# Attention of a two-layer decoder: copies between SBUF rows by DMA instead of by matmul, and an order of its own for each engine

### What is the reference?

```python
def _L0_attn_ref(hidden_states, W_qkv, b_qkv, W_dense, b_dense):   # [8, 512, 256], 16 heads of 16
    qkv = hidden_states @ W_qkv + b_qkv
    ...
    scores = jnp.einsum('bhqd,bhkd->bhqk', q, k) * scale
    scores = scores + causal
    attn = jax.nn.softmax(scores, axis=-1)
    out = jnp.einsum('bhqk,bhkd->bhqd', attn, v)
    ...
    return out @ W_dense + b_dense

x = _layernorm(x + _L0_attn_ref(...))      # a0
x = _layernorm(x + _L0_ffn_ref(...))       # f0
x = _layernorm(x + _L1_attn_ref(...))      # a1: 16 query heads share 4 key heads, no bias
x = _layernorm(x + _L1_ffn_ref(...))       # f1
```

### Which lines change?

The matmuls with `spread`, their evictions and `spread` itself go. The rows of a stack are interleaved (row 4d+r instead of 16r+d), the stacks are set to zero once at the start of a phase, the row of ones is written once, and for each batch SyncE issues 24 DMAs from `pk` to the stacks (12 of q, 12 of k) and one that clears the shift rows. A group's shift row goes in with 2 DMAs instead of 4. `attention_steps` takes the engine, and side work runs on ScalarE, VectorE and SyncE one or two slots behind TensorE. The transposes of `attn` and the output projection write to the `work` banks, not to `misc`. The residual is loaded at slot 2 of the next batch, and the norm's steps move from slots 14 to 29 to slots 22 to 31.

```diff
@@ attention_steps
+FRONT_SLOTS = {("turn_x", 0): 1, ("turn_x", 1): 2, ("project", 0): 5, ("project", 1): 6, ("project", 2): 9,
+               ("project", 3): 10, ("project_v", 0): 24, ("project_v", 1): 36}
+BACK_SLOTS = {("turn_attn", 0): 12, ("turn_attn", 1): 15, ("dense", 0): 18, ("dense", 1): 20}
+MOVE_SLOTS = {9: ("q", 0), 10: ("q", 1), 12: ("k", 0), 13: ("k", 1), 17: ("q", 2), 18: ("k", 2), 20: ("q", 3), 21: ("k", 3)}
+LAGS = {"tensor": {"turn_x": 0, "project": 0, "project_v": 0, "turn_attn": 0, "dense": 0, "values": 0, "shift": 0,
+                   "turn_out": 0},
+        "scalar": {"turn_x": 1, "project": 1, "turn_attn": 1, "values": 2, "shift": 1},
+        "vector": {"turn_x": 2, "project": 2, "project_v": 1, "turn_attn": 2, "dense": 1, "turn_out": 1},
+        "sync": {"shift": 2},
+        "gpsimd": {}}
...
@@ first_steps
-        if units < LEAD and last_stack < i:
-            steps.append(("rowmax", *divmod(units, GROUP_UNITS)))
-            units += 1
...
+        if step[0] == "project_v":
+            for _ in range(4):
+                steps.append(("rowmax", *divmod(units, GROUP_UNITS)))
+                units += 1
@@ SyncE
-                for j in range(GH):
-                    row = j // 2 * HALF + SHIFT_ROW
-                    sp.dma_start(q_stack[par][row:row + 1, 2 * g + j % 2, :].bitcast(F32),
-                                 shift[j:j + 1, :].bitcast(F32)).then_inc(shift_in, 16)
+                for a in range(2):
+                    row = a * HALF + SHIFT_ROW
+                    sp.dma_start(q_stack[par][row:row + 1, 2 * g:2 * g + 2, :].bitcast(F32),
+                                 shift[2 * a:2 * a + 2, :].bitcast(F32)).then_inc(shift_in, 16)
+            def move_part(eng, par, t, stack, first, r, part):
+                tiles = stack.shape[1] // 4
+                eng.dma_start(stack[r::PARTS, t::4, :].bitcast(F32),
+                              pk[part][2 * HD * t:2 * HD * (t + 1), first:first + tiles, :].bitcast(F32)
+                              ).then_inc(stack_in[t // 2], 16)
...
+                for r, part in enumerate((0, 0, 1) if which == "q" else (0, 1, 0)):
...
+            for which, t in (("q", 0), ("k", 0), ("q", 1), ("k", 1), ("q", 2), ("k", 2), ("q", 3), ("k", 3)):
+                move_stack(first_uses, 0, which, t)
             move_shift(0, 0, 0)
@@ ScalarE
-                if what == "stack_q":
-                    act.wait_ge(stack_psum, m * (QS + KS) + (stack_number[step] + 1))
-                    nc.scalar.activation(q_stack[par][:, i, :], work[bank][:], ACT.Copy).then_inc(work_read[bank], 1)
-                if what == "stack_k":
...
@@ TensorE
-                if what in ("stack_q", "stack_k"):
-                    kind, tile = (0, i // 4) if what == "stack_q" else (2, 2 + i // 4)
-                    if i % 4 == 0:
-                        put_away(m, ("project", tile))
-                    bank = take(m, step)
-                    nc.tensor.matmul(bank[:], k.spread[:, kind, i % 4, :], pk[0][:, tile, :], start=True, stop=False)
-                    nc.tensor.matmul(bank[:], k.spread[:, kind + 1, i % 4, :], pk[1][:, tile, :], start=False,
-                                     stop=True).then_inc(stack_psum, 1)
...
             def stacks_ready(m, g):
-                last = use["stack_k", (g + 1) * k_group - 1]
-                for at in (last - 1, last):
-                    put_away(m, front_steps[at])
+                if g < 2:
+                    pe.wait_ge(stack_in[g], (m + 1) * ((MOVES + 1 - g) * 16))
```

More of the change, by code:

```diff
@@ L24 @@
 HALF = P // 2
-SHIFT_ROW = 3 * HD
+PARTS = 4
+SHIFT_ROW = PARTS - 1
 UNITS = 5
@@ new lines, in attention_steps @@
+def attention_steps(who, has_prev, has_next, front):
+    lags = LAGS[who]
+    side = []
+    for g in range(NG):
+        base = g * GROUP_UNITS
+        if g > 0 or has_prev:
+            side.append((base + VALUES_AT, ("values", g - 1)))
+            side.append((base + TURN_AT, ("turn_out", g - 1)))
+        if g + 1 < NG or has_next:
+            side.append((base + SHIFT_AT, ("shift", g + 1)))
+    if has_next:
+        side += [(FRONT_SLOTS[step], step) for step in front]
+    if has_prev:
+        side += [(slot, step) for step, slot in BACK_SLOTS.items()]
+    side.sort(key=lambda entry: entry[0])
@@ L203, in attention_steps @@
     steps = []
-    for slot in range(NG * GROUP_UNITS):
+    for slot in range(SLOTS):
         g, u = divmod(slot, GROUP_UNITS)
-        steps.append(("probs", g, u))
+        if who != "vector":
+            steps.append(("probs", g, u))
         ahead, unit = divmod(slot + LEAD, GROUP_UNITS)
-        if ahead < NG or has_next:
+        if who in ("tensor", "vector") and (ahead < NG or has_next):
             steps.append(("rowmax", ahead, unit))
[L210 to L225, removed]
@@ new lines, in attention_steps @@
+        steps += [step for at, step in side if step[0] in lags and at + lags[step[0]] == slot]
+        if who == "vector" and has_prev:
+            steps += NORM_SLOTS.get(slot, [])
+        if who == "gpsimd" and has_prev:
+            steps += {9: [("bias",)], 25: [("aggregate",)]}.get(slot, [])
+        if who == "sync":
+            if has_prev and slot == 2:
+                steps.append(("residual",))
+            if has_next and slot in MOVE_SLOTS:
+                steps.append(("move", *MOVE_SLOTS[slot]))
+            if has_prev and slot == 32:
+                steps.append(("store",))
@@ L226, in attention_steps @@
     return steps
 def first_steps(front):
-    k_group = sum(step[0] == "stack_k" for step in front) // NG
     steps, units = [], 0
-    for i, step in enumerate(front):
+    for step in front:
         steps.append(step)
-        g = units // GROUP_UNITS
-        last_stack = front.index(("stack_k", (g + 1) * k_group - 1))
-        if units < LEAD and last_stack < i:
-            steps.append(("rowmax", *divmod(units, GROUP_UNITS)))
-            units += 1
-            if units == GROUP_UNITS + 1:
-                steps.append(("shift", 0))
+        if step[0] == "project_v":
+            for _ in range(4):
+                steps.append(("rowmax", *divmod(units, GROUP_UNITS)))
+                units += 1
@@ L264, in attention_phase, with uses, bank_base, work_uses @@
     VN = NKV
-    q_group, k_group = QS // NG, KS // NG
     front_steps = [("turn_x", c) for c in range(HC)] + [("project", u) for u in range(NPK)]
-    for g in range(NG):
-        front_steps += [("stack_q", g * q_group + i) for i in range(q_group)]
-        front_steps += [("stack_k", g * k_group + i) for i in range(k_group)]
     front_steps += [("project_v", i) for i in range(VP)]
[L272 to L280, removed]
+    back_steps = [("turn_attn", c) for c in range(HC)] + [("dense", i) for i in range(TT // 2)]
+    bank_of = {step: i % 2 for steps in (front_steps, back_steps) for i, step in enumerate(steps)}
+    MOVES = 2 * (PARTS - 1) * 2
+    ONES_MOVES = 2 * (KS * S) // (TT * kv_heads * 2 * HD)
+    def uses(bank, steps):
+        return sum(bank_of[step] == bank for step in steps)
+    def bank_base(n, bank):
+        front, back = uses(bank, front_steps), uses(bank, back_steps)
+        if isinstance(n, int) and n == 0:
+            return front
+        return n * (front + back) + (front - back)
+    def work_uses(n, has_prev, has_next):
+        before = {}
+        counts = [bank_base(n, 0), bank_base(n, 1)]
+        for step in attention_steps("tensor", has_prev, has_next, front_steps):
+            if step in bank_of:
+                bank = bank_of[step]
+                before[step] = (bank, counts[bank])
+                counts[bank] = counts[bank] + 1
+        return before
+    first_uses = {step: (bank_of[step], i // 2) for i, step in enumerate(front_steps)}
+    last_uses = {step: (bank_of[step], (B - 1) * (uses(bank_of[step], front_steps) + uses(bank_of[step], back_steps))
+                        + uses(bank_of[step], front_steps) + i // 2) for i, step in enumerate(back_steps)}
     ctx = ExitStack()
@@ L338, in attention_phase @@
         pk_hi = sem("pk_hi")
-        stack_psum = sem("stack_psum")
+        q_blank = sem("q_blank")
+        k_blank = sem("k_blank")
+        k_ones = sem("k_ones")
+        stack_in = [sem("stack_in0"), sem("stack_in1")]
         v_psum = sem("v_psum")
@@ new lines, in move_part, with move_stack @@
+            def move_part(eng, par, t, stack, first, r, part):
[3 more added lines that the diff above has]
+                              ).then_inc(stack_in[t // 2], 16)
+            def move_stack(where, par, which, t):
+                if t == 0:
+                    counts = []
+                    for tile in ((0, 1) if which == "q" else range(2, NPK)):
+                        bank, before = where["project", tile]
+                        counts.append((bank, before + 1 if isinstance(before, int) else sp.compute_val(before + 1)))
+                    for bank, count in counts:
```

(120 more changed lines are left out.)

101 lines of the change are left out of this document (39 added, 62 removed).

### Where does the old version spend its time?

One profiled execution on the slowest core, in us unless ns is written; L12 is line 12 of the kernel. 1 busy time (PEld: TensorE's weight loads), 2 busy tenths in 40 slices (PEclk: granted clock), 3 DMA queues, 4 the chain that ended last, 5 costly groups with the idle time before them and its releaser, 6 DMA issues. The chain is left out here.

```text
span 2085.7 us, 36213 instructions
## 1 busy us (share of the span) xinstructions
PE 1897.6 (91%) x11762; PEld 1401.2 (67%) x11762; DVE 1235.5 (59%) x3708; ACT 964.0 (46%) x1667; POOL 507.8 (24%) x644
## 2 busy tenths in 40 slices
PE   7999898998499999499989989966999999999998
PEld 4555565564388888455555555535888888888887
DVE  5677676774389898556666756633644443443443
ACT  3766565664243433156656655532433333333332
POOL 0222222223023333201222211210233232332332
PEclk9999999997799999779999999877999999999999
DMA  1001011000201010100110000005321221131120
GB/s 46 22 12 32 23 32 33 32 22 22 101 11 61 30 51 30 53 11 22 33 33 14 29 23 32 22 21 178 112 82 52 92 83 52 66 108 52 61 102 11
DMA packets 84436, 99.25 MB, mean 48 GB/s; under 512 B 12688, under 2 KB 74400, under 8 KB 84256
## 3 DMA queue, kind: packets, MB, share of 16 engines
q1 hardware_dynamic: 84256, 96.91, 14.2%
HBM read 79.32 MB, written 17.04 MB: 46 GB/s over the span
## 5 line engine op out<-in xcount | busy, mean ns | idle before, releaser
L636 DVE CUSTOM_DVE_ANT_0 a_masked<-a_s,key_mask 128x512 bf16<-128x512 f32 (+3 forms) x1024 | 460.2, 486 | 175.0 <-PE a_s L794 171.6
L551 ACT ACTIVATE a_probs<-a_t 128x512 f32<-128x512 f32 x640 | 365.3, 593 | 137.7 <-PE a_t L806 132.6
L458 POOL TENSOR_SCALAR_AFFINE_SELECT a_probs<-a_probs 128x256 f32<-128x256 f32 (+1 forms) x384 | 175.2, 488 | 802.2 <-ACT a_probs L551 802.2
L794 PE MATMUL a_s<-a_k_stack,a_q_stack 64*128 64x512 f32 (+3 forms) x1024 | 322.9, 384 | 11.5 <-DVE a_row_max L636 9.6
L806 PE MATMUL a_t<-a_q_stack,a_k_stack 64*128 64x512 f32 (+3 forms) x1024 | 301.7, 375 | 33.4 <-issue 22.7
L1448 POOL TENSOR_TENSOR f_hT_lo<-f_hidden,f_hT_hi 128x512 fp32r<-128x512 f32 x144 | 186.2, 1293 | 466.3 <-ACT f_hT_hi L1490 466.3
L806 PEld LDWEIGHTS a_t<-a_q_stack,a_k_stack 64*128 64x128 f32 x1024 | 166.7, 193 | 166.0 <-issue 114.1
L1574 DVE TENSOR_TENSOR f_silu<-f_silu,f_comb_rows 128x512 f32<-128x512 f32 x128 | 94.1, 736 | 217.7 <-ACT f_silu L1487 214.9
L1490 ACT ACTIVATE f_hT_hi<-f_hidden 128x512 fp32r<-128x512 f32 x144 | 91.0, 632 | 259.1 <-DVE f_hidden L1581 254.1
L794 PEld LDWEIGHTS a_s<-a_k_stack,a_q_stack 64*128 64x128 f32 x1024 | 168.6, 194 | 45.0 <-DVE a_row_max L636 26.0
L822 PE MATMUL a_o<-a_probs,a_v_ones 128*32 128x512 f32 (+3 forms) x2048 | 175.9, 490 | 4.3 <-POOL a_probs L458 4.3
(11 more groups left out here) (189 smaller groups left out, 3877.1 us busy)
## 6 DMA issues: line engine op xcount, KB each, us to landing
f_comb_rows<-comb_rows SPq DMA_DIRECT2D x64, 512.0 KB, 5.3
stream<-a_normed SPq DMA_DIRECT2D x16, 512.0 KB, 2.8
f_x_in<-stream SPq DMA_DIRECT2D x16, 512.0 KB, 4.8
f_x_res<-stream SPq DMA_DIRECT2D x16, 512.0 KB, 4.0
a_x_in<-_attn_hidden_states_dram SPq DMA_DIRECT2D x8, 512.0 KB, 4.5
a_q_stack<-a_shift SPq DMA_DIRECT2D x256, 2.0 KB, 1.7
a_x_res<-_attn_hidden_states_dram SPq DMA_DIRECT2D x8, 512.0 KB, 4.0
stream<-f_normed SPq DMA_DIRECT2D x8, 512.0 KB, 2.9
```

Source lines behind the costliest of these rows:

```text
L458: return nc.gpsimd.affine_select(out=blocks, in_=blocks, compare_op=ALU.is_ge, fill=0.0, base=0, pattern=[[0, count], [1, P]], channel_mul ...
L551: nc.scalar.activation(probs[g % 2][:, pair, unit, :], t_bank[u % 2][:], ACT.Exp, scale=SCALE).then_inc(exp_done, 1)
L636: last = nc.vector.tensor_tensor_reduce(masked[u % 2][:, col:col + keys], s_bank[u % 2][:, col:col + keys], k.key_mask[:, S - keys:], 1.0, ...
L794: last = nc.tensor.matmul(s_bank[u % 2][:, col:col + keys], q[:, qt * P:(qt + 1) * P], key[:, 0:keys], start=i == 0, stop=True, skip_group ...
```

### How fast was the old version?

| | us |
|---|---|
| time, median of 3 runs (2085.31 to 2091.12) | 2085.56 |
| the profiled execution, its own time | 2087.44 |
| its span in the trace | 2085.7 |
| TensorE busy | 1897.6 (91%) |
| VectorE busy | 1235.5 (59%) |
| ScalarE busy | 964.0 (46%) |
| GpSimd busy | 507.8 (24%) |

### What happened to the run time?

New time over old: 1.0083, so slower.

| | before | after |
|---|---|---|
| time, median, us | 2088.14 (2085.31 to 2091.12, 4 runs) | 2103.01 (2101.64 to 2104.58, 4 runs) |
| ratio | | 1.0083, 95% interval 1.0062 to 1.0105 |
| profiled execution, its time / its span | 2087.44 / 2085.7 | 2104.36 / 2102.6 |
| TensorE busy | 1897.6 | 1847.4 |
| mean granted clock of TensorE | 0.935 | 0.886 |

The kernel is 0.8% slower, not 5.5% faster. The phases are told apart by the first load of each (issued at 4.5, 543.8, 874.1 and 1411.1 us before, and at 3.6, 556.4, 887.9 and 1427.3 us after): `a0` went from 539.3 to 552.8 us, `a1` from 537.0 to 539.4, and `f0` and `f1` changed by 1.2 and 0.7 us.

What follows compares the result with a forecast made beforehand. TensorE was taken as the limit in both attentions: 2086 us less 148 for removed pairs, plus 20 for VectorE waits, 8 for first batches and 5 for late moves, gives 1971 us, 1940 to 2020 in 8 cases of 10.

Steps and rivals of the forecast that it cites:

- Whatever leaves TensorE's stream there shortens the phase: Both attentions: removing 224 stack matmul pairs at 0.66 us each saves at most 148 us, until VectorE takes over.
- VectorE would make TensorE wait 20 us: Attention batches: VectorE, 84% busy, delays TensorE 1.5 us a batch in `a0`, 1 us in `a1`, 20 us together.
- The lag of side work gives back a few us: Attentions: running side work behind TensorE was claimed to recover a few us.
- First batches, 8 us: First batch of each attention phase: nothing hides its 24 moves, costing 4 us a phase, 8 us.
- The moves fit in: Attention batches: 12 moves, 1.5 MB, land in 10 to 14 us before row scores; 5 us for late ones.
- The danger that was named for the other side: Attentions: shift rows queue behind SyncE's moves at 2 us each, ending near 2110 us; slower given 0.05.

### Why was the prediction wrong?

The forecast was 1971 us, and the kernel took 2103.

**The step that failed: "Whatever leaves TensorE's stream there shortens the phase", 224 pairs at 0.66 us, 148 us.** The pairs did leave, and 0.66 us was read at full clock. But the sum took the clock as given. In these kernels it depended on what TensorE did, and the 128-row matmuls that went had held it up between the projections. **The main cause of the outcome is this: TensorE's granted clock in the two attentions fell from 0.97 and 0.93 to 0.88 and 0.84.** It was shown from both sides. With the stack matmuls alone cut to 16 columns in the kernel before, order and evictions kept and no moves, about 101 us of work left TensorE, its waits in the profile hardly changed in sum (19.6 against 19.0 us in 350), its clock in `a0` fell to 0.86, and the kernel took 2108.65 us against 2084.75. With 83 us of idle matmuls (nothing reads them) put into the changed kernel in the slots ahead of and in the falls of its clock, it came back to 0.98 and 0.93 and the time fell from 2103.01 to 2070.86 us.

An estimate of its size from the windows of `a0`, 100 to 450 us: a mean of 0.88 means half clock in 2 x 0.12 = 24% of 350 us, 84 us, against 6% or 21 us before; 63 us more at half speed are 31 us of lost work in the 5.7 batches of a stretch, so 5.5 us a batch and 88 us for 16 batches, if TensorE was the limit throughout. The waits went from 19.0 to 40.6 us in 350, 3.8 us a batch, 60 us in all. Together that is 148 us, of the 163 to be explained (the pairs' 148, and the 15 by which the kernel is slower); the first batches' 13 us, below, are most of the rest. The same working gives 6.9 us a batch for the clock of the kernel with thin stack matmuls, where 7.8 are to be explained (101 and 24 us over 16 batches). How clock and waits split is an estimate: they are not independent, since VectorE, and with thin stack matmuls ScalarE too, was full ahead of some of the falls (3.94 of 4.00 us of VectorE ahead of one of them), so that a removed matmul there probably left only emptiness in TensorE. That may also be why idle matmuls in these slots cost so little; it was not tested apart.

**VectorE would make TensorE wait 20 us: too small, by about three times.** The waits put down to VectorE and ScalarE rose from 6.0 to 27.7 us in 350, that is some 61 us in 16 batches; 9.6 of the 27.7 us are for `a_pk_lo` and go with the lags. ScalarE was left out as not needing its 224 evictions gone; yet TensorE waits 8.4 us in 350 for its exponentials (2.7 before). VectorE's load was taken as a mean of 84%, but the change bunches it. Ten slots of the kernel before, and then ten of the kernel after, into which the layer norm's steps were moved:

```profile
194.80:207.20 12.40, 12.40 (x88) 6.75 (x86) 10.08 (x46) 10.36 (x20) 3.84 (x7) 1.00 0.03 7
206.70:219.90 13.20, 11.29 (x90) 7.56 (x90) 12.79 (x53) 6.53 (x13) 3.75 (x7) 0.83 0.21 49
```

VectorE went from 10.08 of 12.40 us to 12.79 of 13.20, nearly without a break: these slots became slower at fewer matmuls, though a part of them also ran at half clock (0.83 in the mean). No run put the norm's steps back, so this part is read from the trace and not shown.

**"The lag of side work gives back a few us": the wrong sign.** With all lags at 0 the changed kernel takes 2057.93 us, 45 less. VectorE's subtraction of the third projection, two slots late in slot 11 and behind that slot's row maxima, frees the `work` bank only when TensorE already wants it in slot 12 for the transposes of `attn` (8.6 us of waits in 350), and SyncE, which takes the last shift of a batch two slots later, issues the next load of `x_in` later (7.6 us). Both waits are gone, or nearly, without lags (0 and 0.5 us), though the one for row maxima grows from 9.7 to 26.5 us. All lags were changed at once, so no run splits the 45 us among them. The late load is also a gap ahead of a fall of the clock.

**First batches, 8 us: too small, about 13.** The third load of `x_in` comes 9.4 us later in `a0` (108.5 against 99.1), and in `a1` 3.7 us later counted from the phase's start, so 13 us. Row scores began 6.0 us later (33.8 against 27.8), where 8 were forecast; from then to 65 us the clock was at half.

**The moves fit in: right.** 128 KB land in 2.7 to 2.9 us, and in steady batches TensorE waits for no stack and 1.6 us in 350 for shift rows. The danger that was named for the other side, a queue of moves ahead of the shift rows, did not come about; the kernel ended there by another way.

On the clock the Trainium skill has a page, "TensorE: Matmul & The Clock Gate"; its section "The HAM clock gate" says that the clock has two states and that recent activity decides. The traces agree: short windows stand mostly at 1.00 or near 0.50, and the same 32 matmuls took 2.36 us at the one and 3.92 us mostly at the other. Its section "HAM oscillation" ties the low state to waits for data. The changed kernel agrees in part, as the clock fell behind 4 us with 2.73 us busy; in the kernel with thin stack matmuls the clock fell behind 4 us with records in 3.58 us and hardly a wait shown, so waits alone don't account for its falls. Here the measurement decides.

### What carries over to other kernels?

Before counting a removed matmul as time, look at what TensorE does around it: where only narrow matmuls and transposes stay, and another engine is full, the clock may take the gain, so read the granted clock by stretch and price a variant at both levels. If it falls at the same slots in each turn of a loop, put dense work into those slots and ahead of them, as the kernel before did unawares; here even idle matmuls paid. And a lag moves a wait on to whoever wants the result next, if that is in the same slot or the one behind: check each lagged step against the next user of its bank or queue.

### What did the runs show of the hardware?

- Less work, slower kernel: some 101 us of 128-row matmuls taken out of TensorE's stream made the kernel 24 us slower, at nearly the same sum of waits in the profile (19.6 against 19.0 us in 350) and a clock in `a0` of 0.86 in place of 0.97.
- The clock also fell where TensorE's records showed it busy: with little but key and row scores on 64 rows it had records in 3.58 of 4.00 us at full clock and stood at 0.57 in the next 8 us.
- More extra work did not mean a higher clock: 106 us of it spread evenly over the groups took the kernel to 2125.97 us and `a0`'s clock to 0.89; 83 us in the slots ahead of and in the falls (and into another bank) took it to 2070.86 us and 0.98.
- Copies between SBUF rows of 128 KB, from 32 rows to 32 others, landed in 2.7 to 2.9 us each, with the next issued about every 0.6 us.
